# Row numbers of an embedding gather: four operations for six, the ids of block 0 loaded by themselves, scratch in PSUM

**Profiler page.** One profiled execution on the slowest core, in us unless ns is written; L12 is line 12 of the kernel. 1 busy time (PEld: TensorE's weight loads), 2 busy tenths in 40 slices (PEclk: granted clock), 3 DMA queues, 4 the chain that ended last, 5 costly groups with the idle time before them and its releaser, 6 DMA issues.

```text
span 571.2 us, 18231 instructions
## 1 busy us (share of the span) xinstructions
PE 515.0 (90%) x7507; PEld 395.2 (69%) x7507; DVE 357.5 (63%) x585; ACT 302.8 (53%) x709; POOL 396.4 (69%) x420
## 2 busy tenths in 40 slices
PE   0688988999999999989878999999998998999988
PEld 0565465777777777857666777777777785877776
DVE  6667568676757676656553767676657665666721
ACT  1346655656556464645443555556555463556543
POOL 4777777777777777777777777777777777777000
PEclk9798999999999999999897999999999998999999
DMA  7521331222323141413223122222323141322120
GB/s 225 182 64 29 74 97 25 73 56 68 59 57 72 28 98 29 99 29 88 40 62 67 28 79 48 76 53 66 60 51 76 29 99 29 81 44 69 35 62 2
DMA packets 51750, 37.25 MB, mean 65 GB/s; under 512 B 32529, under 2 KB 41553, under 8 KB 51409
## 3 DMA queue, kind: packets, MB, share of 16 engines
q1 hardware_dynamic: 37825, 22.25, 14.0%
q0 software_dynamic: 13312, 13.66, 12.3%
q10 hardware_dynamic: 529, 0.14, 0.1%
HBM read 27.09 MB, written 8.92 MB: 63 GB/s over the span
## 4 chain that ended last, share of the span: by engine, by line
POOL 35%; PE 33%; issue 14%; DVE 9%; ACT 4%; DMA 3%; ACTq 0%; DVEq 0%
POOL rows L445 35%; PE head_ps L565 5%; PE u_ps L497 5%; PE y_ps L514 3%; PE front_ps L473 3%; PE z_ps L525 3%; DVE y_sum L1012 3%; DMA rows<-in_table,idx_all 2%; ACT y_sq L790 2%; PE y_ps L511 2%; PE head_ps L538 2%; DVE items L1019 2%; PE front_ps L465 1%; PE head_ps L539 1%; PE head_ps L542 1%
## 5 line engine op out<-in xcount | busy, mean ns | idle before, releaser
L445 POOL DMA_INDIRECT rows<-in_table,idx_all x416 | 396.2, 952 | 131.7 <-issue 125.6
L1012 DVE TENSOR_REDUCE y_sum<-y_sq 128x32 f32<-128x1024 f32 x64 | 78.0, 1219 | 85.7 <-ACT y_sq L790 84.2
L497 PE MATMUL u_ps<-pat,rows_n 128*64 128x192 f32 (+4 forms) x1024 | 84.5, 309 | 7.0 <-DVE rows_n L1005 7.0
L773 ACT ACTIVATE row_std<-row_var,eps_sb 128x8 f32<-128x8 f32 (+1 forms) x64 | 19.2, 300 | 128.7 <-DVE row_var L995 125.1
L497 PEld LDWEIGHTS u_ps<-pat,rows_n 128*64 128x64 f32 x1024 | 71.3, 142 | 18.6 <-issue 9.7
L1019 DVE TENSOR_TENSOR items<-y_ps,y_inv 128x1024 f32<-128x1024 f32 x64 | 78.4, 1224 | 2.2
L790 ACT ACTIVATE y_sq<-y_ps 128x1024 f32<-128x1024 f32 x64 | 65.5, 1023 | 26.4 <-PE y_ps L514 26.1
L465 PEld LDWEIGHTS front_ps<-eye_sb,rows 128*128 128x128 f32 x208 | 22.5, 145 | 65.4 <-issue 39.0
L514 PE MATMUL y_ps<-u_sb,ws_g 64*128 64x512 f32 x256 | 66.8, 595 | 0.0
L473 PE MATMUL front_ps<-gram,rows_t 128*128 128x128 f32 x416 | 59.7, 284 | 1.8 <-ACT rows_t L767 1.8
L525 PEld LDWEIGHTS z_ps<-items 128*32 128x32 f32 x4096 | 45.7, 110 | 20.9 <-DVE items L1019 7.7
(11 more groups left out here) (144 smaller groups left out, 677.3 us busy)
## 6 DMA issues: line engine op xcount, KB each, us to landing
spill<-pair_mem SPq DMA_DIRECT2D x16, 544.0 KB
rows<-in_table,idx_all POOLq DMA_INDIRECT x416
dense_mem<-in_dense SPq DMA_DIRECT2D x4, 512.0 KB, 4.8
dense_sb<-in_dense SPq DMA_DIRECT2D x32, 64.0 KB
head_mem<-in_wl SPq DMA_DIRECT2D x1, 1280.0 KB
w_sb<-in_w SPq DMA_DIRECT2D x1, 1280.0 KB
packed<-spill SPq DMA_DIRECT2D x32, 30.0 KB
packed<-spill SPq DMA_DIRECT2D x16, 54.0 KB
```

Of the source, the lines that this page charges most:

```text
L445: pool.indirect_dma_start(rows[h][:, t, :], None, table, bass.IndirectOffsetOnAxis(ap=idx_all[:, at:at + 1], axis=0)).then_inc(gathered[h] ...
L497: ins = nc.tensor.matmul(u_ps[64 * x:64 * x + 64, (lo - b0) * PROJ:(hi - b0) * PROJ], rows_n[:, ch * CHUNK_TILES + t, :], pat[:, t, lo - t ...
L1012: V.tensor_reduce(out=y_sum[:], in_=y_sq[:], axis=AX, op=ALU.add).then_inc(y_summed, 1)
```

**Starting point.**

| | before |
|---|---|
| time, median of 3 runs | 574.32 us (572.0 to 574.7) |
| profiled execution: its own time / its span | 573.02 us / 571.2 us |
| PE busy | 515.0 us (90%) |
| DVE busy | 357.5 us (63%) |
| ACT busy | 302.8 us (53%) |
| POOL busy | 396.4 us (69%), of it 396.2 us in 416 gathers, mean 952 ns |
| chain that ended last | POOL 35%, PE 33%, issue 14%, DVE 9%, ACT 4%, DMA 3% |

**Task.**

```python
e = jnp.stack([tbl_0[ids[:, 0]], ..., tbl_25[ids[:, 25]]], axis=1)   # 2048 x 26 x 64
x = layer_norm(dense_t @ Wd.T)
y = layer_norm(einsum('bnd,ed->bne', e, Ws))
y = swapaxes(layer_norm(einsum('bne,pn->bep', y, Wsi)), 1, 2)
T = concatenate([x[:, None, :], y], axis=1)                         # 33 vectors of 128
Z = einsum('bnd,bmd->bnm', T, T)                                    # lower triangle: 528 values
z = layer_norm(Zflat @ Wl.T) * mask
h = relu(concatenate([z, dense_t]) @ W_top1 + b_top1)
y = relu(h @ W_top2 + b_top2) @ W_top3
```

**Modification.** Three things. The ids are loaded by two DMAs, those of block 0 first, with a semaphore each; sizes and bases get semaphores of their own, where before one semaphore stood for all three loads. Per part, six operations on DVE become four: comparison and multiplication are fused, and the two clamps are fused. The scratch of these operations moves from SBUF to banks 1 and 2 of `head_ps`, and a copy of the sizes is put into bank 1 by one new operation, since a fused operation reads them there.

```diff
-        ids_f, ids_g = [pair_mem[:, h * BLOCKS * TILES:(h + 1) * BLOCKS * TILES] for h in range(2)]
+        ids_f, ids_g = [head_ps[:, h, 0:BLOCKS * TILES] for h in (1, 2)]
+        size_ps = head_ps[:, 1, BLOCKS * TILES:BLOCKS * TILES + CHUNK_TILES]
...
-            load(w_in[0], ids_raw[:], ids)
+            load(ids_in[0], ids_raw[:, 0:TILES], ids[:, 0:TILES])
+            load(ids_in[1], ids_raw[:, TILES:], ids[:, TILES:])
...
-            pool.wait_ge(first_ready, 6)
+            pool.wait_ge(first_ready, 4)
             gather(0)
-            pool.wait_ge(ids_ready, 6)
+            pool.wait_ge(ids_ready, 4)
...
-            act.dma_start(size_sb[:], size_c).then_inc(w_in[0], 16)
-            act.dma_start(base_sb[:], base_c).then_inc(w_in[0], 16)
+            act.dma_start(size_sb[:], size_c).then_inc(sizes_in, 16)
+            act.dma_start(base_sb[:], base_c).then_inc(bases_in, 16)
...
-            dve.wait_ge(w_in[0], 3 * 16)
+            dve.wait_ge(sizes_in, 16)
+            V.tensor_copy(size_ps, size_sb[:]).then_inc(size_less, 1)
             V.tensor_scalar(last_sb[:], size_sb[:], -1.0, None, ALU.add).then_inc(size_less, 1)
...
-                V.tensor_scalar(f, raw, 0.0, None, ALU.is_lt).then_inc(done, 1)
+                dve.wait_ge(size_less, 2)
+                V.scalar_tensor_tensor(by_tile(f), by_tile(raw), 0.0, const(size_ps), ALU.is_lt,
+                                       ALU.mult).then_inc(done, 1)
                 dve.wait_ge(done, 1)
-                V.tensor_tensor(by_tile(g), by_tile(f), const(size_sb), ALU.mult).then_inc(done, 1)
+                V.tensor_tensor(g, raw, f, ALU.add).then_inc(done, 1)
                 dve.wait_ge(done, 2)
-                V.tensor_tensor(f, raw, g, ALU.add).then_inc(done, 1)
+                V.scalar_tensor_tensor(by_tile(f), by_tile(g), 0.0, const(last_sb[:]), ALU.max,
+                                       ALU.min).then_inc(done, 1)
                 dve.wait_ge(done, 3)
-                V.tensor_scalar(g, f, 0.0, None, ALU.max).then_inc(done, 1)
-                dve.wait_ge(done, 4)
-                dve.wait_ge(size_less, 1)
-                V.tensor_tensor(by_tile(f), by_tile(g), const(last_sb), ALU.min).then_inc(done, 1)
-                dve.wait_ge(done, 5)
-                V.tensor_tensor(by_tile(to), by_tile(f), const(base_sb), ALU.add).then_inc(done, 1)
-
+                dve.wait_ge(bases_in, 16)
+                V.tensor_tensor(by_tile(to), by_tile(f), const(base_sb[:]), ALU.add).then_inc(done, 1)
+
+            dve.wait_ge(ids_in[0], 16)
             row_numbers(0, 1, first_ready)
...
+            dve.wait_ge(ids_in[1], 16)
             row_numbers(1, BLOCKS, ids_ready)
```

More of the change, by code:

```diff
@@ L204, in build_program @@
         o_ps = head_ps[:, 2, :]
+        ids_f, ids_g = [head_ps[:, h, 0:BLOCKS * TILES] for h in (1, 2)]
+        size_ps = head_ps[:, 1, BLOCKS * TILES:BLOCKS * TILES + CHUNK_TILES]
+        ids_in = [sem(f"ids_in{h}") for h in range(2)]
+        sizes_in = sem("sizes_in")
+        bases_in = sem("bases_in")
         w_in = [sem(f"w_in{n}") for n in range(6)]
@@ L1142, in const @@
                 def const(t):
-                    return t[:].unsqueeze(1).to_broadcast([P, 2 * (hi - lo), CHUNK_TILES])
-                V.tensor_scalar(f, raw, 0.0, None, ALU.is_lt).then_inc(done, 1)
+                    return t.unsqueeze(1).to_broadcast([P, 2 * (hi - lo), CHUNK_TILES])
+                dve.wait_ge(size_less, 2)
+                V.scalar_tensor_tensor(by_tile(f), by_tile(raw), 0.0, const(size_ps), ALU.is_lt,
+                                       ALU.mult).then_inc(done, 1)
                 dve.wait_ge(done, 1)
-                V.tensor_tensor(by_tile(g), by_tile(f), const(size_sb), ALU.mult).then_inc(done, 1)
+                V.tensor_tensor(g, raw, f, ALU.add).then_inc(done, 1)
                 dve.wait_ge(done, 2)
-                V.tensor_tensor(f, raw, g, ALU.add).then_inc(done, 1)
+                V.scalar_tensor_tensor(by_tile(f), by_tile(g), 0.0, const(last_sb[:]), ALU.max,
+                                       ALU.min).then_inc(done, 1)
                 dve.wait_ge(done, 3)
-                V.tensor_scalar(g, f, 0.0, None, ALU.max).then_inc(done, 1)
-                dve.wait_ge(done, 4)
-                dve.wait_ge(size_less, 1)
-                V.tensor_tensor(by_tile(f), by_tile(g), const(last_sb), ALU.min).then_inc(done, 1)
-                dve.wait_ge(done, 5)
-                V.tensor_tensor(by_tile(to), by_tile(f), const(base_sb), ALU.add).then_inc(done, 1)
+                dve.wait_ge(bases_in, 16)
+                V.tensor_tensor(by_tile(to), by_tile(f), const(base_sb[:]), ALU.add).then_inc(done, 1)
+            dve.wait_ge(ids_in[0], 16)
             row_numbers(0, 1, first_ready)
```

**Estimate beforehand.** The prediction took POOL's unbroken issue of 416 gathers as the bound; 0.7 us at the first gather plus perhaps 0.4 us over the next few made about 1.1 us less, so 573.2 us, range 571.2 to 574.7.

**After the run.** Run time stayed within half a per cent, down by 0.28%.

| | before | after |
|---|---|---|
| time, median of 22 runs each | 573.61 us (571.52 to 575.70) | 571.76 us (570.21 to 573.17) |
| ratio, 95% interval | | 0.9972 (0.9963 to 0.9981) |
| profiled execution: its own time / its span | 573.02 / 571.2 us | 570.55 / 568.7 us |
| first gather / 8th / last, start | 5.65 / 15.38 / 527.38 us | 4.52 / 13.41 / 525.45 us |

By the ratio the change makes the kernel 0.28% faster, 1.6 us (1.1 to 2.1); the two medians are 1.85 us apart. The two profiled executions are 2.5 us apart, which is within what single executions of one kernel scatter; the interval is the better measure.

What follows compares the result with a forecast made beforehand.

Steps and rivals of the forecast that it cites:

- That POOL bounds the kernel, and that a gain at the first gather reaches the end: POOL's 416 gathers, issued in a row from 5.65 us: whatever the first gains should pass to the last and the end.
- The first gather was to gain 0.7 us: Head of the kernel: DVE starts at 3.55 us instead of 4.02, its chain ends at about 4.7 instead of 5.38.
- the sizes' 2.8 us to landing: Loads at the head: sizes land at about 0.75 + 2.8 = 3.55 us, when DVE can start.
- the prediction's chain of DVE: DVE before the first gather: a copy, the subtraction and four dependent operations at 0.2 us spacing, ending at about 4.7 us.
- The gathers beside DVE's work on 390 columns were to gain 0.4 us: First few gathers, up to 1.29 us against a mean of 0.95: two operations fewer shorten the stretch, perhaps 0.4 us gained.
- One load more in SyncE's queue: Weight loads at the head: each put back by about 0.4 us, but the first transposes do not wait for the weights.
- The way to the other side: Preparation on DVE and PE: slow PSUM operands and later weights start the first blocks late, never made up; 575.5 us.
- The sum: Whole kernel: the first gather's 0.7 us and the next gathers' 0.4 us, about 1.1 us less, 0.2% of the time.

**Why the prediction was right in direction and mis-sized in its terms.**

Main cause of the outcome. The kernel takes 1.6 us less (ratio 0.9972, interval 0.9963 to 0.9981) because POOL's unbroken queue of 416 gathers is ahead by 1.97 us at its 8th gather: 1.13 us because the first gather starts at 4.52 us instead of 5.65, and 0.84 us because the gathers behind it are not slowed any more. At the gather after which the last chain of work goes over to PE it is still ahead by 1.94 us (501.73 against 503.67 us). The first part comes from the loads: with the loads split alone, and nothing fused, the first gather started at 4.58 us and the time fell by 0.21% (0.08 to 0.34%). The second comes from the operations: with DVE held until every load had landed, so that the first gather started at 5.66 us as before, the fused operations still brought 0.23% (0.11 to 0.36%).

- That POOL bounds the kernel, and that a gain at the first gather reaches the end: right for this change. After the change POOL waits for nothing but its own issue gap (126.5 us in 415 gaps), and from the start of the 8th gather to that of the last it takes 512.0 us in both kernels. With the first gather held back by 5.49 us the time rose by 5.5 us, though the first transposes moved by only 3.15 us. In the changed kernel these transposes gained only 0.44 us, much less than the time did, and with the ids in one load they came another 1.02 us earlier without a further gain that the times show (0.9967 against 0.9972); so an earlier start of compute isn't the cause.
- The first gather was to gain 0.7 us, since the sizes would land at 3.55 us and DVE's chain would end at 4.7 us. This is the mis-sized term: it gained 1.13 us. The sizes landed by 2.77 us and the chain ended at 4.23 us, held up at its last operation by the bases. The step that failed took the sizes' 2.8 us to landing as given, while the change itself shortened it to 2.0 us by leaving 13 KB of ids in front instead of 208 KB. With the ids in one load again the sizes were used at 3.46 us and the first gather started at 4.97 us, which is what the prediction's chain of DVE gives.
- That fewer operations shorten DVE's chain to the first gather was part of that step, and it wasn't what counted: six operations behind the split loads end at 4.30 us, four at 4.23, both held by the bases.
- The gathers beside DVE's work on 390 columns were to gain 0.4 us because the stretch gets shorter. They gained 0.84 us, and for another reason. With six operations in SBUF, but none of them TENSOR_SCALAR, the stretch on DVE was longer than with the split alone (3.69 us against 3.28), and gathers 2 and 3 took 0.94 us each instead of 1.28 and 1.30. So the kind of operation sets the price, and fusing helped because it took both TENSOR_SCALAR operations away. The Trainium skill ("SBUF — State Buffer", section "Who interferes with whom") says that `tensor_scalar` can enter modes that contend with GpSimd, while `tensor_tensor` has no such mode but, with both inputs in SBUF, contends with GpSimd's reads. The traces agree in the direction: the gathers took 1.28 against 0.94 us, and a TENSOR_TENSOR on 390 columns with both inputs in SBUF that began within 0.02 us of a gather took 0.60 to 0.62 us against 0.56 or 0.57. They do not show how the gathers are lengthened. In the kernel before, as with the split alone, each of the two slow gathers began 0.12 to 0.14 us after a TENSOR_SCALAR on 390 columns had ended, while the first gather, beside which the first of these operations began, took 1.08 us as in every run.
- One load more in SyncE's queue was to put the weights back by 0.4 us without harm. The last weights of the first group were waited for until 11.60 us instead of 9.76, which is 1.8 us (in the profiles of the five other kernels with the split it was 10.11 to 11.27), and DVE waited 1.03 us for them; harmless it was: the first transposes wait for rows and came at 20.99 us against 21.43, and with the ids in one load, where they came at 19.97, the times show no difference.
- The way to the other side, fused operations slowed by PSUM operands: it didn't happen. The fused operations on 390 columns took 0.54 and 0.57 us, as an unfused TENSOR_TENSOR in SBUF does (0.57). Where the scratch lies does not show in the time: with the scratch back in SBUF the kernel took 571.46 us against 571.76.

The sum was 1.1 us less, and the measurement gives 1.6 (1.1 to 2.1). The forecast of 573.2 us lies 1.4 us above the measured 571.76; half of that is the starting point, since it set out from 574.32 us, the median of three runs, where 22 runs give 573.61. Part of the agreement was luck: the second gain came because the fused operations happened to replace both TENSOR_SCALAR operations, and the smaller number of operations, which was the reason given, is not what brought it.

What stays open. The variant with split loads, six operations and no TENSOR_SCALAR had the same head of the queue as the changed kernel (8th gather at 13.38 us) and yet gained only 0.10% (0 to 0.20%). A lead at the head therefore doesn't reach the end in every case, and where that variant lost it is not known. And the split of 1.6 us into two parts is shown for the starts of the gathers; the two parts run alone gained 1.2 and 1.3 us, which is more together than the whole, but with intervals of 0.7 us on either side.

**What to carry to other kernels.**

Look for the engine whose queue has no wait in it from its first instruction to its last: what starts it earlier, or shortens its instructions, can be worth that much at the end. Then measure the time all the same, since one variant here gave most of such a lead back. When a load is split or moved, price again the landings of the small loads beside it, for they change too. Where POOL issues gathers while DVE works, look at the length of each gather beside each kind of DVE operation, before counting DVE's operations.

**What the runs showed of the hardware that was not expected.**

The late part of the kernel can give back over 1 us through TensorE's clock. About 505 us into the span PE waits for rows and goes on with transposes. In the changed kernel (first fence: start, length, idle time before) it had waited 1.87 us and the granted clock stayed at 1.00; with the scratch in SBUF (second fence) it had waited 2.32 us, and the same work ran at half speed.

```profile
505.41 0.66 PE L471 MATMUL front_ps<-eye_sb,rows 128*128 128x128 f32 x4 [1.87 <-DMA rows<-in_table,idx_all]
506.00 1.26 PE L503 MATMUL u_ps<-pat,rows_n 128*64 128x96 f32 x16
```

```profile
505.26 1.12 PE L471 MATMUL front_ps<-eye_sb,rows 128*128 128x128 f32 x4 [2.32 <-DMA rows<-in_table,idx_all]
506.30 2.30 PE L503 MATMUL u_ps<-pat,rows_n 128*64 128x96 f32 x16
```

The stretches of that execution with the scratch in SBUF: the window, its length, busy time of PE (instructions), granted clock, DMA share, GB/s.

```profile
502.00:505.00 3.00, 0.94 (x6) 1.00 0.18 33
505.00:507.00 2.00, 1.74 (x12) 0.55 0.07 16
507.00:509.00 2.00, 2.00 (x16) 0.59 0.19 33
509.00:511.00 2.00, 2.00 (x12) 1.00 0.17 33
```

The granted clock is 0.55 and 0.59 there, so nearly all of the stretch at 1.2 GHz, and 1.00 (2.4 GHz) around it. The transposes and the projection together took 3.34 us from 505.26 to their end at 508.60, against 1.85 us in the changed kernel: 1.5 us on the path to the end. In five of the eight kernels profiled this work ran at a granted clock of 0.50 to 0.55 and took 3.16 to 3.34 us, after PE had waited 2.29 to 2.46 us for rows; in the other three it ran at 1.00 and took 1.84 or 1.85 us, after waits of 0.93, 1.08 and 1.87 us. So a lead of the gathers can be spent here: with the scratch in SBUF these transposes began 0.15 us earlier than in the changed kernel, and this work ended 1.34 us later.

The variant with split loads and six operations, none of them TENSOR_SCALAR, is one of the five (0.55 after a wait of 2.46 us). This does not explain its small gain: the split alone, the scratch in SBUF and the ids in one load are among the five too and gained 0.21 to 0.33%, and its profiled execution, with the low clock in it, took 572.37 us, less than its median of 573.13. With one profile of each kernel it can't be said how often each of them falls into it.
